# Attention over a graph on one core: the softmax shift as a max over eight chunk maxima and a scalar operation, and two small VectorE operations moved

**Profile.** The page is one execution under the profiler, slowest core; times in us unless marked ns, Lnnn a source line. Parts: engine busy times, 40 slices in busy tenths (PEclk is TensorE's granted clock), DMA queues, the critical chain, the costliest instruction groups (busy, mean ns, idle before and its releaser), DMA issues.

```text
span 650.4 us, 19450 instructions
## 1 busy us (share of the span) xinstructions
PE 600.0 (92%) x6530; PEld 437.9 (67%) x6530; DVE 595.1 (91%) x1568; ACT 460.3 (71%) x567; POOL 467.7 (72%) x294
## 2 busy tenths in 40 slices
PE   6987999999999999999999999999999999999983
PEld 4444677667666766677666766676667666776772
DVE  4798999999999999999999999999999999999951
ACT  4555777867777778777877777777777787778761
POOL 1125787778777877788778877787778777887760
PEclk9997999999999999999999999999999999999987
DMA  8999999999999999999999999999999999999661
GB/s 184 214 215 194 171 183 173 185 160 180 173 181 167 174 171 183 168 169 183 179 170 168 176 178 174 168 180 173 179 168 174 172 182 168 169 185 178 121 122 39
DMA packets 285251, 111.41 MB, mean 171 GB/s; under 512 B 266800, under 2 KB 275760, under 8 KB 284720
## 3 DMA queue, kind: packets, MB, share of 16 engines
q1 hardware_dynamic: 276448, 77.61, 63.5%
q0 software_dynamic: 8784, 33.56, 32.5%
HBM read 69.73 MB, written 2.10 MB: 110 GB/s over the span
## 4 chain that ended last, share of the span: by engine, by line
PE 58%; DVE 14%; issue 14%; DMA 9%; ACT 2%; DVEq 1%; POOL 1%; SPq 1%; POOLq 0%; ACTq 0%
PE ps L672 15%; PE ps L656 14%; PE ps L657 12%; DVE rows L493 8%; PE ps L673 8%; PE ps L666 6%; DMA dt_parts<-d_parts 4%; DMA q_lo<-dt_parts 2%; DVE maxes L493 1%; DMA mask<-in_adj_dram 1%; DMA x_rows<-in_x_dram 1%; PE ps L708 1%; PE ps L709 1%; DVE p_lo L506 1%; PE ps L752 1%
## 5 line engine op out<-in xcount | busy, mean ns | idle before, releaser
L493 DVE CUSTOM_DVE_ANT_0 rows<-ps,mask 128x512 f32<-128x512 f32 x512 | 338.4, 682 | 12.5 <-PE ps L657 10.6
L381 ACT ACTIVATE rows<-rows,shift,exp_scale 128x2048 f32<-128x2048 f32 x128 | 268.6, 2099 | 4.5 <-DVE shift L500 4.4
L303 POOL TENSOR_TENSOR d_parts<-rows,d_parts 128x2048 f16<-128x2048 f32 x64 | 261.9, 4093 | 1.8
L656 PE MATMUL ps<-k_split,q_hi 128*128 128x512 f16 x512 | 196.7, 384 | 28.5 <-DVE maxes L493 23.6
L387 ACT CAST p_hi<-ps 128x1024 f16<-128x1024 f32 x128 | 128.7, 1005 | 122.7 <-PE ps L666 122.7
L298 POOL CAST d_parts<-rows 128x2048 f16<-128x2048 f32 x64 | 120.9, 1889 | 104.6 <-ACT rows L381 97.3
L657 PE MATMUL ps<-k_split,q_lo 128*128 128x512 f16 x512 | 194.8, 380 | 0.0
L506 DVE TENSOR_TENSOR p_lo<-ps,p_hi 128x1024 f16<-128x1024 f32 x128 | 155.3, 1213 | 1.7 <-ACT p_hi L387 1.6
L666 PE MATMUL ps<-ident,rows 128*128 128x128 f32 x1024 | 135.8, 277 | 3.0 <-ACT rows L381 3.0
L666 PEld LDWEIGHTS ps<-ident,rows 128*128 128x128 f32 x1024 | 119.0, 142 | 21.8 <-ACT rows L381 2.7
L656 PEld LDWEIGHTS ps<-k_split,q_hi 128*128 (+1 forms) x512 | 49.9, 97 | 94.1 <-DVE maxes L493 75.7
(11 more groups left out here) (67 smaller groups left out, 458.4 us busy)
## 6 DMA issues: line engine op xcount, KB each, us to landing
x_cols<-in_adj_dram POOLq DMA_DIRECT2D x58, 512.0 KB, 6.3
mask<-in_adj_dram POOLq DMA_DIRECT2D x3, 1024.0 KB, 8.8
x_rows<-in_x_dram SPq DMA_DIRECT2D x4, 512.0 KB, 5.7
out_dram<-normed SPq DMA_DIRECT2D x32, 64.0 KB, 5.9
q_hi<-dt_parts SPq DMA_DIRECT2D x4, 256.0 KB, 11.8
q_lo<-dt_parts SPq DMA_DIRECT2D x4, 256.0 KB, 13.9
dt_parts<-d_parts SPq DMA_TRANSPOSE x64, 8.6
q_hi<-dt_parts SPq DMA_DIRECT2D x4, 192.0 KB, 5.2
```

What stands on the lines that cost most here:

```text
L303: nc.gpsimd.tensor_tensor(d_parts[:, h, 1, :], rows[:, h, SEND_COLS], d_parts[:, h, 0, :], ALU.subtract)\
L381: nc.scalar.activation(rows[:, h, c], rows[:, h, c], ACT.Exp, bias=shift[:, h:h + 1], scale=exp_scale[:, :], accum_out=sums[:, par, h, par ...
L493: nc.vector.tensor_tensor_reduce(out=rows[:, h, c], in0=ps[:, SCORE + j % 2, :], in1=mask[:, tile_par, c], scale=1.0, scalar=2 * MASKED, o ...
L656: nc.tensor.matmul(ps[:, SCORE + j % 2, :], q_hi[:, h, tile_cols], k_split[:, h, c], start=True, stop=False)
```

**Old kernel.**

| what | value |
| --- | --- |
| median of three runs (lowest, highest) | 652.54 us (650.79, 653.35) |
| the profiled execution's own time | 652.07 us |
| its span | 650.4 us |
| VectorE (DVE) busy, whole span | 595.1 us (91%) |
| TensorE (PE) busy, whole span | 600.0 us (92%) |
| ScalarE (ACT), GpSimd (POOL) busy | 460.3 us (71%), 467.7 us (72%) |
| stretch 100 to 560 us (460 us): PE, DVE busy | 440.01 us, 443.25 us |
| in that stretch, PE's waits before line 656 that a max pass of line 493 ended | 15.3 us in 26 waits |
| mean granted TensorE clock | 0.985 of full speed |

**Reference program.**

```python
# x (4096, 128) f32, adj (4096, 4096) int32 of 0 and 1, HEADS = 2, DH = 64
q, k, v = (x @ Wq, x @ Wk, x @ Wv), each reshaped to (4096, 2, 64)
scores = einsum('nhd,mhd->hnm', q * 64 ** -0.5, k)
scores = where(adj > 0, scores, -9e15)
attn = softmax(scores, axis=-1)
sat = einsum('hnm,mhd->nhd', attn, v).reshape(4096, 128)
out = concatenate([sat[:2048] @ weightr, sat[2048:] @ weightd]) + bias
result = layernorm(x + leaky_relu(out, 0.01))
```

**Modification.** The shift was one operation that added a constant to each of the eight chunk maxima, scaled, and took the minimum, with an accumulator that held the result. Now a max over the eight chunk maxima gives `top`, and a second operation scales it and adds ten. In the slots the first stands behind the last max pass and the second right behind it, except where `add_eps` stands between them (slots with h = 0). `mask_half` and `leaky` or `invert_sums` stand behind `take(0)` and no longer ahead of it (`invert_sums` stood behind it already, without the mask). `mean_variance` and `add_eps` move behind `take(7)`. In the warm-up the first shift comes one max pass earlier. The constant tile `lifts` and its two setup steps go.

```diff
+            def top_of(unit, h):
+                wait_apart(dve, scores_taken, CH * (unit + 1))
+                nc.vector.tensor_reduce(top[:, h:h + 1], maxes[:, h, :], AX.X, ALU.max).then_inc(tops_ready, 1)
+
             def shift_of(unit, h):
-                wait_apart(dve, scores_taken, CH * (unit + 1))
-                nc.vector.tensor_tensor_reduce(out=lifted[:, :], in0=maxes[:, h, :], in1=lifts[:, :],
-                                               scale=neg_scale[:, :], scalar=FARTHEST, op0=ALU.add, op1=ALU.min,
-                                               accum_out=shift[:, h:h + 1]).then_inc(shifts_ready, 1)
+                wait_apart(dve, tops_ready, unit + 1)
+                nc.vector.tensor_scalar(shift[:, h:h + 1], top[:, h:h + 1], neg_scale[:, :], LIFT, ALU.mult, ALU.add)\
+                  .then_inc(shifts_ready, 1)
...
-                    if n == CH:
+                    if n == CH - 1:
+                        top_of(0, 0)
                         shift_of(0, 0)
+            top_of(1, 1)
             shift_of(1, 1)
...
+                    take(0)
                     if h == 1 and not last:
                         mask_half(tile + 2, r, 0)
                     elif h == 0 and not (first and r == 0) and not (last and r == 1):
                         mask_half(tile + 1, 1 - r, 1)
                     if h == 0 and not first:
                         leaky(tile - 2)
-                    take(0)
-                    if h == 1:
+                    elif h == 1:
                         invert_sums(tile, r)
                     take(1)
...
                     if h == 0 and not first:
                         statistics(tile - 2, r)
                     take(5)
-                    if h == 0 and not first:
-                        mean_variance(tile - 2, r)
                     lower_turn(2 * unit + 1, 2 * k + 1)
                     take(6)
+                    take(7)
+                    if h == 0 and not first:
+                        mean_variance(tile - 2, r)
+                    if not end:
+                        top_of(unit + 2, h)
                     if h == 0 and not first:
                         add_eps(tile - 2, r)
-                    take(7)
                     if not end:
                         shift_of(unit + 2, h)
```

More of the change, by code:

```diff
@@ L26 @@
 WARM_BANKS = 6
-FARTHEST = 3.0e38
 FIRST_TILES = 3
@@ L79, in gnn_layer @@
         maxes = sb("maxes", [P, HEADS, CH], F32)
-        lifts = sb("lifts", [P, CH], F32)
-        lifted = sb("lifted", [P, CH], F32)
+        top = sb("top", [P, HEADS], F32)
         shift = sb("shift", [P, HEADS], F32)
@@ L135, in gnn_layer @@
         scores_taken = sem("scores_taken")
+        tops_ready = sem("tops_ready")
         shifts_ready = sem("shifts_ready")
@@ L163, in gnn_layer @@
         Q_COPIES = 16
-        SETUP_STEPS = 11
+        SETUP_STEPS = 10
         carrier = {name: sem(f"carrier_{name}") for name in ("DVE", "Pool", "SP")}
@@ L329, in _ @@
             nc.gpsimd.memset(power[:, :], -0.5).then_inc(power_ready, 1)
-            pool.wait_ge(peaks_ready, X_LOADS + 3)
+            pool.wait_ge(peaks_ready, X_LOADS + 2)
             nc.gpsimd.partition_all_reduce(peaks_all[:, :], peaks[:, :], P, bass.bass_isa.ReduceOp.max)\
@@ L536, in offset_of @@
                                         ALU.mult, ALU.mult).then_inc(offset_ready, 1)
-            nc.vector.memset(lifts[:, :], -LIFT * LIMIT ** 2 / SCALE).then_inc(peaks_ready, 1)
             nc.vector.memset(peaks[:, 7:8], 0.0).then_inc(peaks_ready, 1)
@@ L564, in _ @@
             dve.wait_ge(setup, 7)
-            nc.vector.tensor_scalar(lifts[:, :], lifts[:, :], recip2[:, 0:1], recip2[:, 1:2], ALU.mult, ALU.mult)\
-              .then_inc(setup, 1)
             nc.vector.tensor_scalar(exp_scale[:, :], qk_pow2[:, :], SCALE / LIMIT ** 2, None, ALU.mult).then_inc(setup, 1)
@@ L628, in pair @@
                     take(5)
+                    lower_turn(2 * unit + 1, 2 * k + 1)
+                    take(6)
+                    take(7)
                     if h == 0 and not first:
                         mean_variance(tile - 2, r)
-                    lower_turn(2 * unit + 1, 2 * k + 1)
-                    take(6)
+                    if not end:
+                        top_of(unit + 2, h)
                     if h == 0 and not first:
                         add_eps(tile - 2, r)
-                    take(7)
                     if not end:
```

**Estimate beforehand.** The prediction took VectorE to set the pace, with TensorE nearly as full. Saving 0.25 us in each of 62 slots, 15 us, less 3 us that comes back, gave 640.5 us, with a range of 631 to 649 us.

**Effect.** Run time went up by 1.4%.

The changed kernel takes 661.68 us (median of 4 runs, 661.11 to 662.29) and the kernel before 652.74 us (4 runs): a ratio of 1.0142, 95% interval 1.0118 to 1.0166. It is slower by 8.9 us, and the prediction had 640.5 us.

The account below looks back on a forecast made before the run.

Parts of the forecast that it names:

- VectorE sets the pace, and the old shift operation is long because it is held until GpSimd's subtraction ends: Slots of about 9.2 us: VectorE busy 443.25 of 460 us; old shift, 659 ns on average, waits for GpSimd's two-input operation.
- The two new operations take 0.50 us for 0.75: On VectorE's path in each slot: about 0.50 us for the two-step shift where there were about 0.75 us.
- the sum: Shift saving on VectorE's path over 62 slots: 0.25 x 62 = 15 us, with little idle time between the new operations.
- The new order helps a little: At the start of a slot: first score bank free about 0.7 us earlier, covering TensorE's waits; no separate gain stated.
- The moved statistics cost nothing new: Statistics moved behind the last max pass: no new cost claimed.
- Some comes back, 3 us: TensorE sets the pace in places, and the mask half may meet GpSimd's later-ending subtraction: 3 us taken off the gain.
- the way to the other side that was named: Mask half held by GpSimd's subtraction, dependent operations cost 0.8 us with waits: 656 us; slower by over 0.5% had chance 0.07.

**Why the forecast missed.**

The forecast was 640.5 us (631 to 649), faster; the measured time is 661.68 us against 652.74 us, slower by 1.2 to 1.7%.

The main cause: the changed kernel bares the time that VectorE's sequencer, the part of the engine that works through register values, waits and branches, needs in its loop. It needs it for waits against register values and for the loop's turn, and the operation taken out and the mask half had covered it. With VectorE's loop written out and nothing else changed in the source, the changed kernel takes 638.33 us, and the kernel before still takes 652.82 us. So the whole loss of 8.9 us is due to the cost of VectorE's loop: without it the change is a gain of 14.5 us (652.82 - 638.33). Writing out the loop takes away the waits against registers, the semaphore increment that stands ahead of an operation with such a wait, and the turn, all at once; no run takes one of them alone. But the sequencer's records show where each lies. In the kernel before, the branch (308.91 us) and the register instruction behind it (309.23 us) run while the held shift lasts (308.77 to 309.68 us); in the changed kernel, of the 0.70 us between the shift's end and the max pass at the loop's turn, 0.20 us pass until the first record behind the branch, 0.37 us go to three register instructions and a semaphore instruction, and 0.13 us pass until the max pass starts.

- *VectorE sets the pace, and the old shift operation is long because it is held until GpSimd's subtraction ends.* This holds. In 53 of the 55 slots between 100 and about 603 us the old operation ended 0.03 to 0.04 us after the subtraction, whether it took 0.30 or 0.94 us. The Trainium skill, "SBUF — State Buffer", section "Who interferes with whom", says that a VectorE instruction with two SBUF inputs contends with a GpSimd instruction that reads SBUF, and that the one that comes second is blocked until the other is through. By that rule the old shift waits and a max over one tensor does not, and the traces agree: in the changed kernel 58 of the 64 new maxes lie wholly within a subtraction, and they take 161 to 164 ns like the others.
- *The two new operations take 0.50 us for 0.75, so 0.25 x 62 = 15 us are saved on VectorE's path.* Here the sum failed, in the words "the same idle time before the first, little between them". The durations were right (162 and 214 ns for 157 and 204). But "little between" was taken without a row. Wherever the code is written out 0.03 to 0.04 us lie between two dependent operations; in the loop, where the wait's value is in a register and the wait stands on an increment of its own, it is 0.15 us. From the last max pass to the shift's end that makes 0.15 + 0.16 + 0.15 + 0.21 = 0.67 us, without what follows. What follows was left out of the sum: gaps of 0.15, 0.26, 0.14 and 0.70 us behind the shift in four slots, 1.25 us together. An operation of 0.21 us gives the sequencer too little time to work ahead; the old one, 0.3 to 0.9 us long, gave enough, and its own length hid both the waits and the loop's turn. With the two-step shift alone, all else as before, the kernel took 655.01 us, 0.5% more than before, and the stretch from the last max pass to the mask half was 0.77 us a slot where it had been 0.75: nothing of the 0.25 us was saved.
- *The new order helps a little, since the first score bank is free 0.7 us earlier.* In the loop it was the other way round. With the mask half and leaky put back ahead of the first max pass, the changed kernel took 653.14 us; the move costs 8.5 us of it. A mask half directly behind the shift starts with a gap of 0.02 us or none in three slots of four and 0.44 us at the loop's turn; the first max pass in that place, which has more waits ahead of it in the program, starts after 0.14 to 0.26 us and 0.70 us. Every second slot (h = 0) begins with a wait for TensorE's first chunk in it, but a short one. With VectorE's loop written out its first max pass starts 0.55 us after the second matmul of its chunk began, in the loop 0.68 us after it, and 1.12 us at the turn. So of the gaps of 0.26 and 0.70 us only 0.13 us each are TensorE's. TensorE then waits in its turn for banks, 33.2 us for 15.3 between 100 and 560 us. Of the 0.44 us at the loop's turn, 0.20 us pass until the first record behind the branch, and 0.24 us go to a register instruction and a semaphore instruction ahead of the mask half. With VectorE's loop written out the order does help: the first max pass ahead of the mask half gives 638.33 us, behind it 649.61 us.
- *The moved statistics cost nothing new.* This holds: with the two-step shift and the mask half ahead the kernel took 653.14 us with the statistics moved and 655.01 us with them in their old place.
- *Some comes back, 3 us, because the mask half may meet the subtraction.* It didn't: in the changed kernel, from 88 us on, the mask half starts 0.3 to 1.4 us after the subtraction's end and takes 0.69 us, and with the subtraction cut by a quarter four slots took 37.53 us, as without the cut. Of the way to the other side that was named (656 us, by a held mask half and two dependent operations that cost 0.8 us with their waits), the first half is wrong in the same way; the second is close to the 0.77 us a slot of the two-step shift alone. The hold is real, but it bites in another kernel: with mask half ahead and loop written out, every second mask half took 1.6 us, and the time was 649.61 us.

So the time that was forecast is near that of the change on a VectorE whose sequencer is out of the way, 638.33 us. That the 14.5 us won there are so close to the 15 us of the sum is partly luck. From the last max pass to the next slot's first operation that kernel takes 0.36 us in the slots that don't wait, less than the 0.50 us of the sum, and 0.92 to 0.96 us in every second slot, where it waits for TensorE's first chunk. The error was to put the idle time between and behind the new operations at next to nothing without a row from the loop, and not to ask what the long operation had been hiding.

**What to carry to other kernels.**

Before you shorten or remove an operation that is merely waiting, ask what its engine's sequencer does meanwhile. Its records for a source line show whether branch and register instructions stand under the operation. Gaps named "issue", and lags against the releaser that are longer than elsewhere, point the same way. Read all this in slots of the loop and not in setup code. Where short dependent operations follow each other in a hardware loop, writing out the loop on that one engine is a cheap test, and here it decided the sign of the change. Put long operations ahead of waits that the sequencer has to work out, so that they cover them, and operations that a GpSimd operation can hold where that one is through.

**What the runs showed of the hardware.**

- Between two dependent VectorE operations 0.15 us lie where the wait's value is in a register and the wait stands on a semaphore increment of its own: the increment starts 0.04 us after the end of the operation before, and the next operation 0.11 us after that. With a constant and no increment it is 0.04 us.
- The turn of VectorE's loop leaves 0.44 us bare behind an operation of 0.21 us and nothing behind one of 0.9 us. The Trainium skill, "Advanced Engine Details and Errata", section "Control Flow Timing", has about 108 ns for a compare-and-branch. In the changed kernel the branch's record has 50 to 68 ns. At the end of the loop, where it isn't taken, the sequencer's next record starts 0.12 us after the branch's start, which agrees; where it is taken, in 12 of 13 turns, the next record starts 0.32 to 0.36 us after it, about three times the page's figure, and the measured time counts here.
- The bf16 mask conversion is held by GpSimd's subtraction too (1.6 us for 0.69), and ends 0.56 us after it, so most of its work comes after the hold; the held shift of eight columns ends 0.03 us after it.
